# Attention probabilities transposed by DMA for 47 of 64 units, with the values one unit later

**Trace summary.** How to read it: one execution, slowest core, us unless ns; L and a number is a source line. 1 busy time by engine, 2 the same in 40 slices (tenths; PEclk the granted TensorE clock), 3 DMA queues, 4 the chain that set the end, 5 groups by cost and what they waited for, 6 DMA issues and landing times.

```text
span 294.6 us, 8326 instructions
## 1 busy us (share of the span) xinstructions
PE 278.8 (95%) x2644; PEld 246.2 (84%) x2644; DVE 224.2 (76%) x744; ACT 186.5 (63%) x541; POOL 131.3 (45%) x272
## 2 busy tenths in 40 slices
PE   6989999999999999999999999999999999999771
PEld 5767889899998988899898988899898998898560
DVE  4887999996787677776787577776787577776795
ACT  4876778776666566666666566666666576666320
POOL 5699999872224224332244224332244224432055
PEclk9999999999999999999999999999999999999995
DMA  7993300000000000000000000000000000000001
GB/s 261 399 393 123 135 0 2 2 0 3 2 0 3 2 1 2 18 0 0 0 18 0 0 0 0 18 0 0 0 18 0 0 0 0 21 0 2 0 1 53
DMA packets 4947, 10.90 MB, mean 37 GB/s; under 512 B 640, under 2 KB 2880, under 8 KB 4928
## 3 DMA queue, kind: packets, MB, share of 16 engines
q1 hardware_dynamic: 4928, 10.65, 9.9%
HBM read 9.60 MB, written 1.05 MB: 36 GB/s over the span
## 4 chain that ended last, share of the span: by engine, by line
PE 78%; POOL 10%; DVE 6%; issue 4%; ACT 1%; DMA 1%; POOLq 0%; DVEq 0%
PE qk_ps L959 25%; PE o_ps L1035 13%; PE v_ps L979 12%; PE pT_ps L944 7%; PE z_ps L994 6%; PE s_ps L931 6%; PE s_ps L928 3%; PE z_ps L997 3%; POOL probs L420 2%; POOL w_lo L429 2%; POOL probs L418 1%; POOL w_raw L405 1%; PE aux_ps L908 1%; DVE xn L306 1%; POOL w_hi L407 1%
## 5 line engine op out<-in xcount | busy, mean ns | idle before, releaser
L418 POOL TENSOR_SCALAR probs<-probs,inv_sum 128x128 f32<-128x128 f32 x63 | 24.5, 389 | 122.6 <-DVE inv_sum L773 122.6
L959 PE MATMUL qk_ps<-xT_hi,w_hi 128*128 (+1 forms) x252 | 61.9, 273 | 0.4 <-DVE xT_lo L602 0.4
L959 PE MATMUL qk_ps<-xT_lo,w_hi 128*128 (+1 forms) x252 | 61.9, 273 | 0.0
L764 DVE SCALAR_TENSOR_TENSOR qk_lo<-qk_ps,qk_hi 128x512 f16<-128x512 f32 x63 | 43.5, 690 | 12.1 <-ACT qk_hi L514 9.8
L959 PE MATMUL qk_ps<-xT_hi,w_lo 128*128 (+1 forms) x252 | 48.1, 273 | 0.0
L496 ACT ACTIVATE pT_hi<-pT_ps 128x384 f16<-128x384 f32 x64 | 31.4, 491 | 26.1 <-PE pT_ps L944 25.5
L554 ACT ACTIVATE z_hi<-z_ps 128x256 f16<-128x256 f32 x64 | 24.5, 383 | 36.6 <-PE z_ps L997 35.7
L737 DVE CUSTOM_DVE_ANT_0 neg_scores<-s_ps,mask 128x128 f32<-128x128 f32 x64 | 18.6, 290 | 36.4 <-PE s_ps L931 36.3
L514 ACT ACTIVATE qk_hi<-qk_ps 128x512 f16<-128x512 f32 x63 | 36.4, 578 | 3.5 <-PE qk_ps L959 3.5
L1035 PE MATMUL o_ps<-w_hi,z_hi 128*128 (+1 forms) x127 | 34.7, 273 | 2.3 <-DVE z_lo L804 1.7
L756 DVE SCALAR_TENSOR_TENSOR pT_lo<-pT_ps,pT_hi 128x384 f16<-128x384 f32 x64 | 35.1, 549 | 0.9 <-ACT pT_hi L496 0.7
(11 more groups left out here) (164 smaller groups left out, 760.5 us busy)
## 6 DMA issues: line engine op xcount, KB each, us to landing
w_raw<-in_weights_dram SPq DMA_DIRECT2D x16, 512.0 KB, 6.2
out_dram<-out_sb SPq DMA_DIRECT2D x8, 128.0 KB, 1.7
x_sb<-in_x_dram SPq DMA_DIRECT2D x3, 256.0 KB, 8.3
x_sb<-in_x_dram SPq DMA_DIRECT2D x2, 128.0 KB, 2.1
rw_sb<-in_router_w_dram SPq DMA_DIRECT2D x1, 64.0 KB, 9.0
eb_sb<-in_expert_b_dram SPq DMA_DIRECT2D x1, 64.0 KB, 8.9
rb_sb<-in_router_b_dram SPq DMA_DIRECT2D x1, 32.0 KB, 8.7
```

The costliest lines, as they stand in the source:

```text
L418: nc.gpsimd.tensor_scalar(probs[:, s, 0:P], probs[:, s, 0:P], inv_sum[:, s, 0:1], P_SCALE, ALU.mult, ALU.mult)
L764: nc.vector.scalar_tensor_tensor(out=qk_lo[:, k % 2, :], in0=qk_bank(t, k)[:, :], scalar=QKV_DOWN, in1=qk_hi[:, k % 2, :], op0=ALU.mult, o ...
L959: last = nc.tensor.matmul(qk_bank(t, k)[:, part * SEQ:(part + 1) * SEQ], w[i][:, h, base + c * P:base + (c + 1) * P], xT[j][:, c, cols], s ...
```

**Timings so far.**

| what | value |
| --- | --- |
| time, median of 3 runs | 296.54 us (296.38 to 297.97) |
| profiled execution, span of its records | 294.6 us |
| TensorE matmul, busy | 278.8 us (95%), 2644 instructions |
| VectorE busy | 224.2 us (76%) |
| ScalarE busy | 186.5 us (63%) |
| GpSimd busy | 131.3 us (45%) |
| chain that ended last, share by engine | PE 78%, POOL 10%, DVE 6%, issue 4% |

**Reference program.**

```python
xn = layernorm(x)                                  # x: 4 x 256 x 256
q, k, v = (einsum('bsd,hed->bhse', xn, W) for W in (W_Q, W_K, W_V))
scores = einsum('bhse,bhme->bhsm', q, k) / sqrt(128)
pattern = softmax(where(causal, -1e9, scores))
z = einsum('bhsm,bhme->bhse', pattern, v)
x = x + layernorm(einsum('bhse,hde->bsd', z, W_O))
flat = layernorm(x)
p = softmax(flat @ router_w.T + router_b)          # 64 experts
topk_w, topk_idx = top_k(p, 8)
ffn = flat * sum(topk_w) + einsum('tk,tkh->th', topk_w, expert_b[topk_idx])
out = x + layernorm(ffn)
```

**Change tried.** For units 15 to 61 the probabilities are no longer transposed by TensorE. ScalarE makes their high part and GpSimd their low part in SBUF, before the transpose, side by side in one tile of 128 x 768 float16; SyncE then starts one DMA that transposes the six blocks of 128 x 128 from SBUF to SBUF. The three TensorE transposes, the ScalarE copy out of PSUM and the VectorE subtraction of such a unit are gone. The product with the values comes one unit later (in the code of unit U, that of U-1), and the head is added for U-2. The loops are written out, all unit numbers are constants. The output of a sequence's 16 heads is summed in PSUM and copied once by ScalarE, where VectorE added partial sums after every eight units; the last two tiles read their sum from PSUM. The steps of the routed layer stand one unit later or more after the attention of their tile.

```diff
+CROSSBAR = range(15, 62)
...
         @block.sync
+            def turn_on_crossbar(U):
+                sp.wait_ge(probs_split, crossbar_count(U))
+
+                sp.wait_ge(z_summed, U - 1)
+                sp.dma_start_transpose(pT[:, U % 2, :].rearrange("p (c r) -> p c r", r=P),
+                                       probs[:, U % 2, :]).then_inc(pT_landed[U % 2], 16)
...
+            for U in CROSSBAR:
+                turn_on_crossbar(U)
+                if U in stores:
+                    store(stores[U])
...
         @block.gpsimd
+            def probs_low(U):
+                s = U % 2
+                if on_crossbar(U):
+                    pool.wait_ge(probs_high, crossbar_count(U))
+                    nc.gpsimd.tensor_tensor(probs[:, s, PCOLS:2 * PCOLS], expos[:, s, :], probs[:, s, 0:PCOLS],
+                                            ALU.subtract).then_inc(probs_split, 1)
...
         @block.scalar
+            def pT_high(U):
+                if not on_crossbar(U):
+                    act.wait_ge(probs_turned, tensor_count(U))
+                    nc.scalar.activation(pT[:, U % 2, 0:PCOLS], pT_bank(U)[:, 0:PCOLS],
+                                         ACT.Copy).then_inc(pT_hi_done, 1)
+
+            def probs_hi(U):
+                s = U % 2
+                if on_crossbar(U):
+                    act.wait_ge(probs_scaled, U + 1)
+                    if slot_count(U) > 1:
+
+                        act.wait_ge(pT_landed[s], 16 * (slot_count(U) - 1))
+                    nc.scalar.activation(probs[:, s, 0:PCOLS], expos[:, s, :], ACT.Copy).then_inc(probs_high, 1)
...
         @block.vector
+            def pT_low(U):
+                if not on_crossbar(U):
...
-            def add_attention(t):
-
-                dve.wait_ge(o_summed, t)
-                first = (t - 1) // 2 * 2
-                tiles = attn[:, bass.ds(first, 2), :]
-                nc.vector.tensor_tensor(tiles, o_ps[:, :].rearrange("p (a d) -> p a d", a=2), tiles,
-                                        ALU.add).then_inc(attn_added, 1)
...
         @block.tensor
+            def turn_probs(U):
+                if not on_crossbar(U):
                     pe.wait_ge(probs_scaled, U + 1)
...
+            def values(U):
+                if U >= 0:
+                    g, hh, s = U // 2 % 2, U % 2, U % 2
+                    if on_crossbar(U):
+                        pe.wait_ge(pT_landed[s], 16 * slot_count(U))
+                    else:
+                        pe.wait_ge(pT_split, tensor_count(U))
+                    pe.wait_ge(v_split, U // 2 + 1)
+                    if U > 0:
+                        pe.wait_ge(z_split, U)
...
+            for U in range(1, UNITS - 1):
+                scores(U + 1)
+                turn_probs(U)
+                project_qk(U + 2)
+                add_head(U - 2)
+                project_v(U // 2 + 1, U % 2)
+                if U - 2 in X_TILE_AT:
+                    tokens_turn(X_TILE_AT[U - 2])
+                if U == HEADS - 1:
+                    average_router()
+                for e, step in finish_steps(STEPS, U):
+                    finish(e, step)
+                values(U - 1)
```

More of the change, by code:

```diff
@@ L62, with head_of, batch_of, on_crossbar @@
 STRUCK = -3.0e38
[L65 to L78, removed]
+CROSSBAR = range(15, 62)
+X_TILE_AT = {2 * i - 3: i for i in range(2, TILES)}
+FINISH_FROM = {0: 16, 1: 22, 2: 32, 3: 38, 4: 48, 5: 54}
+def head_of(U):
+    return U % HEADS
+def batch_of(U):
+    return U // HEADS
+def on_crossbar(U):
+    return U in CROSSBAR
+def crossbar_count(U):
+    return sum(1 for u in CROSSBAR if u <= U)
+def slot_count(U):
+    return sum(1 for u in CROSSBAR if u <= U and u % 2 == U % 2)
+def tensor_count(U):
+    return U + 1 - crossbar_count(U)
+def lane_of(e):
+    return e % 3
 def layer_kernel(nc, x, weights, router_w, router_b, expert_b, out):
@@ L159, in layer_kernel, with aux_of, o_bank, qk_bank @@
         aux_ps = [pb("aux_ps"), v_ps[1]]
-        last_o = [o_ps, v_ps[0]]
-        aux_of_lane = [aux_ps[0], s_ps, aux_ps[1]]
+        def aux_of(e):
+            return aux_ps[0] if e < TILES - 2 else (s_ps, v_ps[1])[e % 2]
+        def o_bank(b, a):
+            return pT_ps[:, 0:D] if b == B - 1 and a == 1 else o_ps[:, a * D:(a + 1) * D]
+        def qk_bank(U):
+            return z_ps if U == 1 else qk_ps
+        def pT_bank(U):
+            return pT_ps if U < CROSSBAR[0] else qk_ps
         x_loaded = [sem(f"x_loaded{b}") for b in range(B)]
@@ L169, in layer_kernel @@
         small_loaded = sem("small_loaded")
+        pT_landed = [sem(f"pT_landed{s}") for s in range(2)]
         out_stored = sem("out_stored")
@@ L239, in layer_kernel, with finish_steps @@
         block = ctx.enter_context(nc.Block())
[L242 to L275, removed]
+        def finish_steps(steps, U):
+            return [(e, step) for e, first in FINISH_FROM.items() for step in steps.get(U - first, ())]
         def stats(who, lane, src):
@@ L328, in _ @@
                     sp.dma_start(eb_sb[:, :], expert_b).then_inc(small_loaded, 16)
-            with sp.Fori(0, TILES) as e:
-                sp.wait_ge(out_ready, e + 1)
-                sp.dma_start(out_dram[:, bass.ds(e, 1), :], out_sb[:, bass.ds(e, 1), :]).then_inc(out_stored, 16)
+            stores = {first + 13: e for e, first in FINISH_FROM.items()}
+            for U in CROSSBAR:
+                turn_on_crossbar(U)
+                if U in stores:
+                    store(stores[U])
+            for e in range(TILES):
+                if FINISH_FROM.get(e, UNITS) + 13 not in CROSSBAR:
+                    store(e)
             sp.wait_ge(out_stored, 16 * TILES)
@@ L408, in weights, with vo_low @@
                                             ALU.mult, ALU.mult).then_inc(w_hi_by_pool, 1)
[L410 to L427, removed]
+            def vo_low(h):
+                if EARLY <= h < HEADS:
                     pool.wait_ge(vo_weights_high, h + 1 - EARLY)
@@ new lines, in _ @@
+            for U in range(1, UNITS):
+                weights(U + 6)
+                probs_low(U)
+                normalise_probs(U + 1)
+                vo_low(U + 4)
+                if U in X_TILE_AT:
+                    token_rstd(X_TILE_AT[U])
+                for e, step in finish_steps(STEPS, U):
+                    finish(e, step)
+            finish(6, "attn rstd")
+            finish(7, "attn rstd")
+            finish(5, "norm mix")
+            finish(6, "mid rstd")
+            finish(7, "mid rstd")
@@ L464, in _ @@
+            finish(5, "output")
+            finish(6, "mix eps")
+            finish(7, "mix eps")
+            finish(6, "mix rstd")
+            finish(7, "mix rstd")
         @block.scalar
@@ L577, in _ @@
             weights_high(1, VW, WCOLS)
-            all_units(act, fill, unit)
+            queries_keys_high(0)
+            weights_high(2, 0, VW)
+            weights_high(2, VW, WCOLS)
+            queries_keys_high(1)
+            weights_high(3, 0, VW)
+            exponentials(0)
+            values_high(0)
+            weights_high(3, VW, WCOLS)
+            exponentials(1)
+            pT_high(0)
+            queries_keys_high(2)
+            vo_high(4)
+            vo_high(5)
+            for U in range(1, UNITS):
+                sums_high(U - 2)
+                for e, step in finish_steps(STEPS, U):
+                    finish(e, step)
+                if U == UNITS - 1:
+                    sums_high(U - 1)
+                pT_high(U)
+                probs_hi(U)
+                exponentials(U + 1)
+                queries_keys_high(U + 2)
+                for e, step in finish_steps(STEPS_AT_END, U):
+                    finish(e, step)
+                if U - 3 in X_TILE_AT:
+                    tokens_high(X_TILE_AT[U - 3])
+                if U % 2:
+                    values_high((U + 1) // 2)
+                vo_high(U + 5)
+                if U > HEADS and U % HEADS == 1:
+                    copy_attention(U // HEADS - 1)
+            sums_high(UNITS - 1)
             for step in ("copy mid", "exponentials", "copy chosen"):
-                for lane in (1, 2):
-                    finish(lane, TILES - 3 + lane, step)
+                for e in (6, 7):
+                    finish(e, step)
         @block.vector
@@ new lines, in _ @@
+            weights_low(2, 0, VW, w_hi_by_act, 5, qk_weights_split)
+            negate_scores(0)
+            queries_keys_low(1)
+            weights_low(2, VW, WCOLS, w_hi_by_act, 6, vo_weights_split)
+            invert_sums(0)
+            negate_scores(1)
+            values_low(0)
+            weights_low(3, VW, WCOLS, w_hi_by_act, 8, vo_weights_split)
+            invert_sums(1)
+            pT_low(0)
+            queries_keys_low(2)
+            weights_low(3, 0, VW, w_hi_by_act, 7, qk_weights_split)
@@ new lines, in _ @@
+            later_weights_low(4)
+            for U in range(1, UNITS):
+                negate_scores(U + 1)
```

(154 more changed lines are left out.)

513 lines of the change are left out of this document (182 added, 331 removed).

**Forecast.** TensorE bounds the kernel before; afterwards a loop outside it, about 3.77 us a unit. 8 to 9 us over 47 units and 1 to 1.5 us at the tail sum to 10 us off: 286.5 us, range 280 to 300.

**Outcome.** New time over old: 0.970, so faster.

The changed kernel takes 287.65 us (287.50 to 288.14) against 296.54 us: 0.970 times the time of before, 95% interval 0.968 to 0.972, so 8.9 us less.

The account below looks back on a forecast made before the run.

Parts of the forecast that it names:

- The direction: Whole kernel: faster by over 0.5% with chance 0.69, within 0.5% 0.07, slower 0.24.
- TensorE's relief: Units 15 to 61: three transposes leave TensorE's stream, 0.33 us a unit, 15.5 us over 47 units if TensorE alone counted.
- the limit on the gain of a plain unit: A loop outside TensorE lets a unit fall by only about 0.16 to 0.2 us instead of 0.33.
- the steady gain: Over 47 units, 0.16 to 0.2 us each gives 8 to 9 us; some routed steps on VectorE will show.
- the end: Kernel's tail: it loses an addition and part of GpSimd's work for tile 5, about 1 to 1.5 us less.
- A loop outside TensorE as the new limit of plain units: Scores, maxima, exponentials, copy and split of queries and keys, next scores: 3.67 us, 3.77 with about 0.1 for the release.
- TensorE alone: Without the three transposes TensorE by itself would need 3.60 us for a unit, where one takes 3.93.
- GpSimd and the DMA stay hidden: Each unit: GpSimd's subtraction of about 1.1 us fits its idle time; the DMA stays below 4 us, with some 4.6 available.
- The strongest case for a slower kernel: DMA transpose occupies the queue 4.5 us in each unit, 47 times 0.57 us more, about 322 us; chance of slower 0.24.

**Why the prediction was right in the time, and where its steps missed.**

The forecast was 286.5 us with a range of 280 to 300, and the kernel took 287.65 us, 0.970 times the 296.54 us of before. The direction, TensorE's relief and the limit on the gain of a plain unit (one in which TensorE does nothing of the routed layer) were right. Two terms missed: the steady gain was too small by about 2 us, and the end was expected 1 to 1.5 us shorter and came out 1.7 us longer. They nearly cancelled, so that the time came within 1.2 us is partly luck.

**The cause of the gain.** The transposes go by DMA, and TensorE no longer spends 0.33 us of each unit on three of them. Putting them back on TensorE for units 15 to 47 alone, with everything else of the change kept, gave 295.97 us, 0.999 times the kernel before; over units 16 to 47 it cost 7.3 us (133.11 against 125.83). The written-out loops, the later values and the moved steps do not make the gain by themselves: they are in that kernel too. About 5.8 of the 7.3 us lie in units that TensorE bounds while it does the transposes. The other 1.5 us lie in seven units that the loop outside TensorE bounds even then; in one of them VectorE works without a pause up to the next scores, and the change takes a subtraction of 0.55 us off it.

**A loop outside TensorE as the new limit of plain units (right).** The prediction held that the scores of a unit, their maxima, the exponentials, the high and the low part of queries and keys and the next scores form a loop of about 3.77 us, so that a plain unit would fall from 3.93 to that and not to 3.60. Measured: 3.80 us, with TensorE idle just ahead of the scores. With the low part made for the queries alone, 0.27 us shorter, the changed kernel took 284.47 us, 0.958 of before, and its plain unit 3.66 us; the same cut in the kernel before changed nothing (0.9993, 0.9982 to 1.0003). That is the mark of a limit that has moved.

**The steady gain, 8 to 9 us by the prediction (too small).** It was 10.7 us over units 16 to 61 (191.13 to 180.46 us by the starts of the scores). The step that failed is that one saving of 0.16 to 0.2 us was multiplied by all 47 units, with routed steps expected to cost extra. Against the kernel with units 15 to 47 back on TensorE, the eight of 32 units that are plain and bound by TensorE there gain 0.14 us each. The 17 units in which TensorE also does work of the routed layer gain 0.27: the extra work keeps TensorE at its limit or fills its new hole, and nearly all of the transposes comes off (one such unit fell from 4.33 to 4.05 us). The other seven gain 0.21 on average, through VectorE or the rest of the loop. The mean is 0.23 us.

**TensorE alone, 3.60 us by the prediction (a little low).** With the loop shortened the unit stopped at 3.66 us, of which 0.04 is a gap ahead of the head. It did not matter for the outcome, since 3.80 was the limit.

**The end, 1 to 1.5 us shorter by the prediction (wrong sign).** It became 1.7 us longer, 24.9 against 23.2 us from the last scores. The step that failed is the end's term itself: the prediction counted the additions that went and put nothing for what "one unit later" costs once. When the scores run out, one more unit has values and head to come, and through the single bank of the values each takes a round of 2.26 us (values, high part, low part, head). With a second bank for the values of the last but one unit, and the head before it moved behind them, 1.6 us of that came back, and the kernel took 286.11 us, 0.966 times the time of before. From the last scores to the end of the last head matmul it became 2.5 us longer (7.71 to 10.19), and part of that was made up behind the heads: from the last head matmul's end to the end of the span the kernel before took 15.5 us (279.14 to 294.6) and this one 14.7 (271.07 to 285.8).

**GpSimd and the DMA stay hidden (right).** The subtraction takes 0.91 us; 1.1 was expected. The DMA lands 2.8 us after its issue, where under 4 was expected, inside the 4.65 us from the end of GpSimd's subtraction to the values of a plain unit (153.24 to 157.89). The 4.6 us of the prediction came near that, though its own terms, 3.77 and 3.1 less 2.1, add up to 4.8. In the profiled execution TensorE waited for a transpose once, for 0.16 us. The strongest case for a slower kernel was a DMA of 4.5 us in every unit, with about 322 us (0.57 us in 47 units on top of 296.54 us is 323); it did not come about, since transfers land after 2.8 us and SyncE is held for only 1.2 us by each. How near it was is told by a second DMA transpose, issued ahead of the needed one in each unit: with it, 14 of the 47 needed ones took 3.5 to 4.8 us to land, the values waited 11 times, 7.2 us in all, and the kernel took 297.17 us, all of the gain gone.

The Trainium skill, in "DMA: Bandwidth & Descriptors", section "Latency and other measured facts", has 261 GB/s for a DMA transpose whose middle dimension is not contiguous. In the trace the slices in which one of these transposes moves its data show 192 to 230 GB/s, so it is somewhat slower here. By that page's figure the 192 KB would take about 0.75 us, an estimate; the trace has about 1.1 us of data in the 2.8 us to landing.

In "VectorE: DVE Perf Modes", section "The three transpose paths", the Trainium skill gives 390 ns for a 128 x 128 transpose of bfloat16 on TensorE and 1309 ns for one by DMA. The trace agrees on the order of the two, but what counted here was neither latency: it was 0.33 us of TensorE's stream for three float32 blocks against 2.8 us for six float16 blocks on DMA engines that were almost idle (a share of 0.01 busy from 72 to 276 us of the kernel before).

**What stays open.** How much of the gain needs the routed steps in their new places. In the kernel before with two of three transposes left out, the time fell only to 0.982 (291.15 us), and VectorE's wait of 1.18 us for GpSimd, with the maxima queued behind it, made one unit in eight longer, 4.38 us for 4.22. The change has moved that step, and the same six units take 3.80 to 3.88 us. If they had stayed as long as in that run, that would be some 3 us of the gain, an estimate from that run. DMA transposes with the steps left in place were not tried.

**What to carry to other kernels.**

When work is taken off the busiest engine, look up the second longest loop through the other engines first, and count the gain separately for kinds of units: where the busiest engine has extra work nearly the whole saving comes through, elsewhere only the distance to the next loop. Count also what leaves the other engines with it, as one of them may bound some of the units. Moving a stage one unit later hides a latency in every unit and is paid for once at the end, one full round of the drained stages; add that round to the sum, or give the last units a buffer of their own. A latency that is hidden can still be near its margin: delay it on purpose in one run to see how near.

**What the runs showed of the hardware.**

A DMA transpose of 128 x 768 float16 within SBUF took 2.8 us from issue to landing, held SyncE for 1.21 us, and moved its data as 800 packets in about 1.1 us. With two in each unit, one behind the other, 14 of the 47 second ones landed 3.5 to 4.8 us after their issue, for a reason that the runs did not settle. Three float32 transposes of 128 x 128 on TensorE took 0.33 us of its stream, start to start. GpSimd's subtraction of 384 float32 columns with a float16 result took 0.91 us, less than the 1.1 us that its addition of 256 float32 columns, 0.73 us, gives when scaled up by the columns.
